# Earlier output eviction on VectorE and one common wait ahead of the MLP transposes in a convolutional spectral block

## The chip, the core and the metric

The kernel runs on one core of a Trainium2 chip. The time is the device time of one execution in microseconds. The engines work side by side, each through its own list of instructions in program order, and wait for one another on semaphores: TensorE (PE) for matmuls and transposes, VectorE (DVE), ScalarE (ACT), GpSimd (POOL), and SyncE (SP), which issues the DMAs.

## What is computed

The input x is 16 images of 56 x 56 with 64 channels in float32. First it is whitened over all 50176 pixels, then one block with a spectral filter and an MLP follows. Cut to what matters:

```python
def whiten(x, gamma, beta):
    f = x_flat - mean                     # 64 x 50176
    ff = (1 - EPS) * (f @ f.T / (n - 1)) + EPS * eye(64)
    inv_sqrt = solve_triangular(cholesky(ff), eye(64), lower=True)
    return (inv_sqrt @ f) * gamma + beta

def block(x):
    h = layer_norm(x, n1_g, n1_b)
    xf = rfft2(h, axes=(1, 2))            # 8 blocks of 8 channels
    o1 = relu(complex_matmul(xf, w1) + b1)
    o2 = softshrink(complex_matmul(o1, w2) + b2, 0.01)
    h = irfft2(o2) + h + x
    residual = h
    h = layer_norm(h, n2_g, n2_b)
    h = gelu(h @ mw1 + mb1) @ mw2 + mb2
    return h + residual
```

## The kernel before

A first stage computes the covariance and its factor. After it the 16 images are handled as 8 pairs, each with 112 image rows on the partitions. Step i is a software pipeline over three pairs: it carries pair i through the spectral filter (forward transform over the width `dft_w`, `layer_1`, `layer_2`, inverse transforms `inv_w` and `inv_h`), it carries pair i-1 through the MLP in seven slices of eight image columns each (`mlp`), and it whitens and normalizes pair i+1 (`whiten`, `ev_whiten`, `ln1_*`, `dft_h`). The order of the instructions of every engine is written out by hand in a function `step` for that engine. Data go from engine to engine through eight PSUM banks. A counter in a semaphore says how many results an engine has read out (evicted), and whoever writes into a bank again waits for the count at which its last reader was done.

The names that matter here, on TensorE:

- `layer_1` (L1104) writes eight results; banks 4, 5, 6, 7, 1, 2, 4, 5 in this order. ScalarE reads out numbers 0, 1, 2, 4 and 6 (L1363), VectorE numbers 3, 5 and 7 (L716), with two instructions for each, all into o_g.
- `transpose_n` (L1173) turns the normalized tile n2 (its name in the trace is n) for the MLP of pair i-1. Slice 0 waits for the first half of `multiply_rstd` (L671) on VectorE, and for the output of the pair before to be evicted.
- `whiten` (L1047) makes the seven whitening chunks of pair i+1 in banks 0, 1, 2, 0, 1, 2, 0; chunk 0 is made earlier, chunks 1 and 2 at the place of the change, chunks 3 to 6 inside slice 0 of the MLP. Chunk 3 needs bank 0, which `ev_whiten` (L707) of chunk 0 frees.
- `mlp_in` (L1183) and `mlp_out` (L1192) are the two layers of the MLP, and `turn_out` (L1201) transposes a slice of the result. The last slice of pair i-2 is carried over into step i: `mlp_out` stands at its start and `turn_out` behind the second group of `dft_w`.

On ScalarE, `ev_n2` (L1378) copies the transposed tile to n2T once the layer-1 evictions are done. On VectorE, `ln2_stats` (L626) takes the statistics of seven image columns in seven instructions, `ln2` is a chain of 14 small instructions (L646 to L494) and the first half of `multiply_rstd`, and `ev_mlp` (L742) adds the residual to a slice of the MLP's output and puts it into oslice, from where it is stored. On GpSimd, the residual of the next pair is begun in three parts (L433), each after the `ev_mlp` that last read its buffer; `add_h` (L448) follows, after the first half of `multiply_rstd`.

Of the kernel before, what the change touches and what calls it, by code (L numbers as in the profile page):

```python
# [47 lines left out]
SLICES = 7  # L48
# [4 lines left out]
S1, S2, L1, L2, INVW, FIN, B_CHUNKS = 0, 8, 16, 24, 32, 40, 48  # L53
# [13 lines left out]
B_READERS = [("act",)] * B_CHUNKS  # L67
# [7 lines left out]
def b_done(who, k):  # L75

    return sum(who in readers for readers in B_READERS[:k + 1])


B_ACT, B_DVE = (b_done(who, B_CHUNKS - 1) for who in ("act", "dve"))  # L80
# [110 lines left out]
def build(nc, x, consts, params, out):  # L191
# [5 lines left out]
    with ExitStack() as ctx:  # L197
# [3 lines left out]
        def sem(name):  # L201
            return ctx.enter_context(nc.semaphore(name))
# [94 lines left out]
        b_act, b_dve = sem("b_act"), sem("b_dve")  # L297
# [58 lines left out]
        with nc.Block() as block:  # L356
# [130 lines left out]
            def _(dve):  # L487
# [248 lines left out]
                def ev_mlp(i, s):  # L736
                    k = CH_MLP[i].at["out", s]
                    dve.wait_ge(pe_c, i * C_CHUNKS + k + 1)
                    uses = 4 if s % 2 == 0 else 3
                    if s >= 2 or i > 0:  # L740
                        dve.wait_ge(stored[s % 2], 32 * (i * uses + s // 2))
                    nc.vector.tensor_tensor(  # L742
                        oslice[:, s % 2, :].rearrange("p (w h j) -> p w h j", h=2, j=CH),
                        bank[CH_MLP[i].bank[k]].rearrange("p (w h j) -> p w h j", h=2, j=CH),
                        rf[i % 2][:, s * SW * C:(s + 1) * SW * C].rearrange("p (w j h) -> p w h j", h=2, j=CH),
                        ALU.add).then_inc(c_dve, 1)
# [18 lines left out]
                def step(i, ahead, behind):  # L765
                    def slice_(s, e0, e1, e2, e3):

                        e0()
                        e1()
                        e2()  # L770
                        if behind and s > 0:
                            ev_mlp(i - 1, s - 1)
                        e3()

                    def next_(what, *args):
                        if ahead:
                            what(i + 1, *args)

                    def whitened_next(*ks):
                        if i > 0:  # L780
                            next_(ev_whiten, ks)

                    def stats_next(*parts):
                        if i > 0:
                            next_(ln1_stats, parts)

                    if behind:
                        for k in range(4, 8):
                            ln2_stats(i - 1, k)
                        ln2(i - 1)  # L790
                        if i > 1:
                            ev_mlp(i - 2, SLICES - 1)
                    ev_layer_1(i)
                    if i == 0:
                        folded_weights()
                    if behind:
                        multiply_rstd(i - 1, 1)
                    whitened_next(0, 1, 2)
                    slice_(0, lambda: whitened_next(3, 4), lambda: whitened_next(5),
                           lambda: whitened_next(6), lambda: stats_next(0))  # L800
                    slice_(1, lambda: ev_layer_2(i, [0]), lambda: (ev_layer_2(i, [1]), stats_next(1)),
                           lambda: ev_layer_2(i, [2]), lambda: (ev_layer_2(i, [3]), stats_next(2)))
                    slice_(2, lambda: (ev_layer_2(i, [4]), stats_next(3)),
                           lambda: (ev_layer_2(i, [5]), stats_next(4)),
                           lambda: ev_layer_2(i, [6]), lambda: (ev_layer_2(i, [7]), stats_next(5)))
                    slice_(3, lambda: stats_next(6, 7), lambda: next_(mean_rstd, 0),
                           lambda: next_(ln1_subtract, 0), lambda: None)
                    slice_(4, lambda: next_(ln1_rstd, 0), lambda: next_(ln1_subtract, 1),
                           lambda: next_(ln1_rstd, 1), lambda: None)
                    if i == 0:  # L810
                        ev_inv_h(0, range(8))
                        for k in range(4):
                            ln2_stats(0, k)
                        return
                    slice_(5, lambda: ev_inv_h(i, [0, 1]), lambda: None, lambda: ev_inv_h(i, [2, 3]), lambda: None)
                    if ahead:
                        slice_(6, lambda: ev_inv_h(i, [4, 5]), lambda: (ln2_stats(i, 0), ln2_stats(i, 1)),
                               lambda: ev_inv_h(i, [6, 7]), lambda: (ln2_stats(i, 2), ln2_stats(i, 3)))
# [46 lines left out]
            def _(pe):  # L865
# [162 lines left out]
                def whiten(i, ks):  # L1028

                    pe.wait_ge(*((a_act, i * 7 + 7) if i > 0 else (x0_ready, 1)))  # L1030
                    if i == 1:
                        pe.wait_ge(whitened, 7)
                    if i == 2:
                        pe.wait_ge(whitened, 2 * 7)
                    for k in ks:
                        if i > 2 and k == 0:
                            pe.wait_ge(b_dve, (i - 2) * B_DVE + b_done("dve", FIN + 5))
                        if i > 1 and 0 < k < 3:
                            who = B_READERS[L1 + 3 + k][0]
                            pe.wait_ge(*((b_act, (i - 1) * B_ACT + b_done("act", L1 + 3 + k)) if who == "act"  # L1040
                                         else (b_dve, (i - 1) * B_DVE + b_done("dve", L1 + 3 + k))))
                        if i > 1 and k > 2:
                            pe.wait_ge(whitened, i * 7 + k - 2)
                        t = bank[(FIRST_WHITEN, SECOND_WHITEN, WHITEN)[min(i, 2)][k]]
                        for j in range(4):
                            w = 4 * k + j
                            last = nc.tensor.matmul(t[:, j * 128:(j + 1) * 128], xT[:, w * RP:(w + 1) * RP],  # L1047
                                                    wy[:], start=(i > 0), stop=True, skip_group_check=(i == 0))
                        last.then_inc(pe_a, 1)
# [168 lines left out]
                def step(i, ahead, ahead2, behind):  # L1218
# [30 lines left out]
                    layer_1(i, [2, 4, 6])  # L1249
                    if i == 0:  # L1250
                        folded_weights()
                    if behind:
                        transpose_n(i - 1, 0)
                    if ahead and i > 0:
                        whiten(i + 1, [1, 2])

                    pe.wait_ge(b_act, i * B_ACT + b_done("act", L2 - 1))
                    pe.wait_ge(b_dve, i * B_DVE + b_done("dve", L2 - 1))
                    slice_(0, whiten_next)
                    slice_(1, and_x(1, lambda j: layer_2(i, j)))  # L1260
                    slice_(2, and_x(2, lambda j: layer_2(i, 4 + j)))
# [366 lines left out]
```

## Time and profile before

| | |
|---|---|
| median of 3 runs | 788.0 us (786.13, 788.0, 792.25) |
| the profiled execution | 792.25 us, of it 790.5 us in the span of the trace |
| mean granted TensorE clock | 0.981 of 2.4 GHz |
| busy: TensorE matmuls, VectorE, ScalarE, GpSimd | 93%, 72%, 49%, 36% of the span |

The span is the time between the first and the last instruction of the trace, in which all the stretches below are counted. A step takes about 79 us; step 1 begins near 202 us and the others follow (the place of the change in step 3 is at 375 us, in step 7 at 689 us). A line number is that of the kernel before.

### The profile page before, as it was taken

The numbers are of one execution on the slowest core, as the hardware profiler recorded it, in microseconds if no ns is written. First come the engines' busy times: TensorE is split into PE (matmuls) and PEld (weight loads), VectorE is DVE, ScalarE is ACT, GpSimd is POOL, SyncE is SP. The second block draws the span as 40 slices with busy tenths as digits, with TensorE's granted clock in tenths as the row PEclk, the third lists the DMA queues.
The fourth block names the chain that finished last, engine by engine and source line by source line (L and its number), as shares of the span: only waits on it lengthen the run. The fifth ranks groups of instructions, "written<-read, shape, count | busy, mean of one in ns | idle before, by whom it ended". The sixth has DMA issues, their size and how long they took to land.

```text
span 790.5 us, 24576 instructions
## 1 busy us (share of the span) xinstructions
PE 736.1 (93%) x10489; PEld 495.7 (63%) x10489; DVE 566.4 (72%) x1845; ACT 390.5 (49%) x709; POOL 287.0 (36%) x158
## 2 busy tenths in 40 slices
PE   6988999788789999999999999999999999899887
PEld 5986557666566667666766677567766666557333
DVE  4566998869978587858785878587858794942741
ACT  0012004643746564656465646564656445645365
POOL 7000000771763356235623562356235624552000
PEclk9898999999999999999999999999999999989999
DMA  9974000203000400040004000300000000001001
GB/s 242 245 173 145 3 2 19 68 2 83 3 2 25 118 27 2 27 115 27 2 29 114 26 3 30 111 27 6 30 27 26 8 31 25 26 14 34 22 32 66
DMA packets 11069, 39.83 MB, mean 50 GB/s; under 512 B 1954, under 2 KB 2082, under 8 KB 9506
## 3 DMA queue, kind: packets, MB, share of 16 engines
q1 hardware_dynamic: 10962, 38.27, 17.1%
q8 instruction: 83, 1.36, 0.7%
q14 instruction: 24, 0.20, 0.1%
HBM read 25.42 MB, written 12.85 MB: 48 GB/s over the span
## 4 chain that ended last, share of the span: by engine, by line
PE 74%; DVE 17%; ACT 5%; issue 3%; DMA 0%; ACTq 0%; DVEq 0%
PE psum L1192 11%; PE psum L1183 10%; PE psum L1120 7%; PE psum L1131 6%; PE psum L1160 5%; PE psum L880 4%; PE psum L1047 4%; PE psum L1087 3%; DVE stats L626 3%; ACT o_g L1363 3%; PE psum L1173 3%; PE psum L931 3%; PE psum L1201 3%; DVE n L671 3%; PE psum L1104 3%
## 5 line engine op out<-in xcount | busy, mean ns | idle before, releaser
L1386 ACT ACTIVATE hid<-psum,hbias 128x448 f32<-128x448 f32 x224 | 123.9, 635 | 78.6 <-PE psum L1183 78.6
L459 POOL TENSOR_TENSOR p_y<-layer,clamped 128x512 f32<-128x512 f32 x64 | 75.9, 1186 | 90.9 <-DVE clamped L733 90.9
L438 POOL TENSOR_TENSOR hbuf<-hbuf,prm 128x896 f32<-128x896 f32 (+1 forms) x29 | 53.5, 1847 | 148.2 <-PE psum L1071 148.2
L1183 PE MATMUL psum<-n2T,mw1s 64*128 64x448 f32 x448 | 103.0, 577 | 3.0 <-ACT o_g L1363 2.2
L1192 PE MATMUL psum<-hid,prm 128*64 128x448 f32 x448 | 96.3, 552 | 3.3 <-DVE oslice L742 3.2
L433 POOL TENSOR_TENSOR rbuf<-ybuf,prm 128x512 f32<-128x512 f32 (+2 forms) x10 | 32.5, 3246 | 157.2 <-DVE hbuf L852 129.1
L727 DVE TENSOR_TENSOR layer<-psum,prm 128x512 f32<-128x512 f32 x64 | 40.4, 631 | 41.0 <-PE psum L1120 41.0
L1120 PEld LDWEIGHTS psum<-w2s,o_g 128*64 128x64 f32 x1856 | 60.1, 138 | 15.3 <-issue 11.2
L1131 PEld LDWEIGHTS psum<-cst,p_y 128*128 128x128 f32 x512 | 61.2, 192 | 10.6 <-issue 6.3
L1120 PE MATMUL psum<-w2s,o_g 128*64 128x64 f32 x1856 | 66.1, 224 | 1.6 <-ACT o_g L1363 1.2
L1131 PE MATMUL psum<-cst,p_y 128*128 128x112 f32 x512 | 66.6, 277 | 0.5 <-DVE layer L727 0.5
L1192 PEld LDWEIGHTS psum<-hid,prm 128*64 128x64 f32 x448 | 27.3, 136 | 60.4 <-issue 42.7
L1047 PE MATMUL psum<-wy,xT 128*128 128x128 f32 x448 | 56.1, 279 | 8.9 <-DVE ybuf L707 5.4
L1183 PEld LDWEIGHTS psum<-n2T,mw1s 64*128 64x128 f32 x448 | 41.2, 191 | 32.7 <-issue 23.9
L1047 PEld LDWEIGHTS psum<-wy,xT 128*128 128x128 f32 x448 | 52.1, 192 | 15.1 <-issue 12.4
L1160 PE MATMUL psum<-o_g,cst 58*128 58x448 f32 x256 | 55.5, 554 | 2.9 <-DVE rbuf L755 1.5
L1104 PE MATMUL psum<-p_y,w1s 64*128 64x435 f32 (+1 forms) x256 | 52.8, 541 | 4.5 <-ACT o_g L1363 3.9
L626 DVE BATCH_NORM_STATS2 stats<-ybuf 128x6 f32<-128x64 f32 x392 | 52.9, 207 | 0.9 <-ACT ybuf L1476 0.7
L1395 ACT ACTIVATE mlp_t<-psum,prm 128x448 f32<-128x448 f32 x56 | 35.5, 634 | 36.6 <-PE psum L1192 35.1
L1341 ACT COPY u_r<-psum 120x464 f32<-120x464 f32 x64 | 31.5, 551 | 42.9 <-PE psum L1071 42.8
L931 PE MATMUL psum<-cst 64*64 64x128 f32 x714 | 49.9, 307 | 0.4 <-issue 0.4
L1363 ACT ACTIVATE o_g<-psum,prm 64x435 f32<-64x435 f32 (+1 forms) x80 | 49.3, 617 | 1.3
(138 smaller groups left out, 1338.0 us busy)
## 6 DMA issues: line engine op xcount, KB each, us to landing
xin<-x_dram SPq DMA_DIRECT2D x8, 1568.0 KB, 8.7
out_dram<-oslice SPq DMA_DIRECT2D x112, 112.0 KB
ybuf<-x_dram SPq DMA_DIRECT2D x2, 1568.0 KB, 18.4
fbuf<-x_dram SPq DMA_DIRECT2D x2, 1568.0 KB, 21.5
xin<-x_dram SPq DMA_DIRECT2D x4, 392.0 KB, 5.6
n<-x_dram SPq DMA_DIRECT2D x1, 1568.0 KB, 26.2
n<-x_dram SPq DMA_DIRECT2D x4, 392.0 KB, 18.9
prm<-params_dram SPq DMA_DIRECT2D x1, 742.0 KB, 4.1
```

Source lines behind the costliest of these rows:

```text
L459: nc.gpsimd.tensor_tensor(yk, a, b, ALU.subtract).then_inc(y_ready, 1)
L626: last = nc.vector.bn_stats(stats[:, w, :], src[:, w * C:(w + 1) * C])
L931: nc.tensor.matmul(t[cols, 128:128 + 128], ident[rows, 0:C], ident[rows, 0:128], start=True, stop=True, skip_group_check=True)
L1047: last = nc.tensor.matmul(t[:, j * 128:(j + 1) * 128], xT[:, w * RP:(w + 1) * RP], wy[:], start=(i > 0), stop=True, skip_group_check=(i == 0))
L1104: one = nc.tensor.matmul(t[b][:, 0:(z - a) * KF], w1s[C * b:C * b + C, 256 * s + 128 * half:256 * s + 128 * half + 128], p_v[C * b:C * b + ...
L1120: last = nc.tensor.matmul(t[C * r:C * r + C, j * C:j * C + C], o_g[:, at:at + C], w2s[:, 128 * half + C * r:128 * half + C * r + C], start ...
L1131: last = nc.tensor.matmul(t[:, j * 112:j * 112 + 112], y_v[:, 4 * k + j, :], cc("invw"), start=True, stop=True)
L1160: one = nc.tensor.matmul(t[d][:, 0:7 * C], cc("invh")[rows, RP * m:RP * m + RP], g[rows], start=(m == 0), stop=(m == 1))
L1183: nc.tensor.matmul(t[:, 0:4 * ROWS], mw1s[C * v:C * v + C, HH * m:HH * m + HH], n2T[C * v:C * v + C, s % 2, :], start=True, stop=True).the ...
L1192: last = nc.tensor.matmul(t[C * v:C * v + C, 0:4 * ROWS], pp("mw2")[:, C * m:C * m + C], hid[:, s % 2, m, v, :], start=(m == 0), stop=(m = ...
L1363: last = nc.scalar.activation(dst, src, ACT.Relu, bias=bias)
L1386: nc.scalar.activation(hid[:, s % 2, m, v, :], bank[CH_MLP[i].bank[k]][:, 0:4 * ROWS], ACT.Gelu, bias=hbias[:, m:m + 1]).then_inc(c_act, 1)
```

## The change

On VectorE, `ev_mlp` of the last slice of pair i-2 stood behind all four remaining statistics of pair i-1 and behind `ln2`; now it stands behind the first of the four. On TensorE, chunks 1 and 2 of the whitening waited each for the layer-1 eviction that frees its bank, and the wait for all layer-1 evictions stood in front of slice 0 of the MLP; now this common wait stands ahead of `transpose_n`, and the two single waits are left out. The matmuls of TensorE stand in the same order as before.

```diff
--- before.py
+++ after.py
@@ -785,11 +785,12 @@
                             next_(ln1_stats, parts)
 
                     if behind:
-                        for k in range(4, 8):
+                        ln2_stats(i - 1, 4)
+                        if i > 1:
+                            ev_mlp(i - 2, SLICES - 1)
+                        for k in range(5, 8):
                             ln2_stats(i - 1, k)
                         ln2(i - 1)
-                        if i > 1:
-                            ev_mlp(i - 2, SLICES - 1)
                     ev_layer_1(i)
                     if i == 0:
                         folded_weights()
@@ -1035,10 +1036,6 @@
                     for k in ks:
                         if i > 2 and k == 0:
                             pe.wait_ge(b_dve, (i - 2) * B_DVE + b_done("dve", FIN + 5))
-                        if i > 1 and 0 < k < 3:
-                            who = B_READERS[L1 + 3 + k][0]
-                            pe.wait_ge(*((b_act, (i - 1) * B_ACT + b_done("act", L1 + 3 + k)) if who == "act"
-                                         else (b_dve, (i - 1) * B_DVE + b_done("dve", L1 + 3 + k))))
                         if i > 1 and k > 2:
                             pe.wait_ge(whitened, i * 7 + k - 2)
                         t = bank[(FIRST_WHITEN, SECOND_WHITEN, WHITEN)[min(i, 2)][k]]
@@ -1249,13 +1246,13 @@
                     layer_1(i, [2, 4, 6])
                     if i == 0:
                         folded_weights()
+
+                    pe.wait_ge(b_act, i * B_ACT + b_done("act", L2 - 1))
+                    pe.wait_ge(b_dve, i * B_DVE + b_done("dve", L2 - 1))
                     if behind:
                         transpose_n(i - 1, 0)
                     if ahead and i > 0:
                         whiten(i + 1, [1, 2])
-
-                    pe.wait_ge(b_act, i * B_ACT + b_done("act", L2 - 1))
-                    pe.wait_ge(b_dve, i * B_DVE + b_done("dve", L2 - 1))
                     slice_(0, whiten_next)
                     slice_(1, and_x(1, lambda j: layer_2(i, j)))
                     slice_(2, and_x(2, lambda j: layer_2(i, 4 + j)))
```

On TensorE at the start of step 2, from the last layer-1 group to the MLP, the rows of the kernel before (p_y is what layer 1 reads, n the tile that is transposed, wy the whitening matrix; a name behind "waits" is a semaphore: b_act and b_dve count the evictions of the filter by ScalarE and VectorE):

```order
L1104 MATMUL psum<-p_y,w1s 128x406 [waits b_act]
L1104 MATMUL psum<-p_y,w1s 128x406 x3
L1173 MATMUL psum<-cst,n 128x128 [waits n2_ready]
L1173 MATMUL psum<-cst,n 128x128 x3
L1047 MATMUL psum<-wy,xT 128x128 [waits b_act,whitened,a_act]
L1047 MATMUL psum<-wy,xT 128x128 x3
L1047 MATMUL psum<-wy,xT 128x128 [waits b_dve]
L1047 MATMUL psum<-wy,xT 128x128 x3
L1183 MATMUL psum<-n2T,mw1s 128x448 [waits c_act,b_dve,b_act]
L1183 MATMUL psum<-n2T,mw1s 128x448 x3
L1047 MATMUL psum<-wy,xT 128x128 [waits whitened,a_act]
```

And the same place in the changed kernel:

```order
L1101 MATMUL psum<-p_y,w1s 128x406 [waits b_act]
L1101 MATMUL psum<-p_y,w1s 128x406 x3
L1170 MATMUL psum<-cst,n 128x128 [waits n2_ready,b_dve,b_act]
L1170 MATMUL psum<-cst,n 128x128 x3
L1044 MATMUL psum<-wy,xT 128x128 [waits whitened,a_act]
L1044 MATMUL psum<-wy,xT 128x128 x7
L1180 MATMUL psum<-n2T,mw1s 128x448 [waits c_act]
L1180 MATMUL psum<-n2T,mw1s 128x448 x3
L1044 MATMUL psum<-wy,xT 128x128 [waits whitened,a_act]
```

The waits for b_act and b_dve have moved from the whitening chunks and the MLP up to the first transpose of n; behind it the whitening chunks wait only for whitened and a_act.

On VectorE at the start of step 2, from the last eviction of the inverse transform (fbuf) over the statistics to the first small operations, the difference (- before, + changed):

```order
 L755 TENSOR_TENSOR fbuf<-psum,fbuf 128x28x16 x2
 L742 TENSOR_TENSOR oslice<-psum,rbuf 128x512
-L626 BN_STATS stats<-fbuf 128x6 x42
+L626 BN_STATS stats<-fbuf 128x6 x21
+L742 TENSOR_TENSOR oslice<-psum,rbuf 128x512
+L626 BN_STATS stats<-fbuf 128x6 x21
 L646 TENSOR_TENSOR small<-stats 128x56
 L647 SCALAR_TENSOR_TENSOR small<-stats 128x56
```

The eviction to oslice of the pair before last now stands in the middle of the 42 statistics, with 21 on either side.

The place that it left, after the small operations, between the first half of the multiply (n) and the layer-1 evictions (o_g):

```order
 L494 SCALAR_TENSOR_TENSOR small<-small 128x56
 L671 TENSOR_TENSOR n<-fbuf,small 128x1792
-L742 TENSOR_TENSOR oslice<-psum,rbuf 128x512
 L716 TENSOR_SCALAR o_g<-psum,prm 64x15x29 x2
 L716 TENSOR_SCALAR o_g<-psum,prm 64x14x29 x4
```

The layer-1 evictions follow the multiply directly.

## Rows read from the trace of the kernel before

**Rows 1.** The page, part 1: busy us, share of the span, instructions.

```profile
PE 736.1 (93%) x10489; PEld 495.7 (63%) x10489; DVE 566.4 (72%) x1845; ACT 390.5 (49%) x709; POOL 287.0 (36%) x158
```

**Rows 2.** Windows: length, then busy us of each engine (instructions), granted clock, DMA share, GB/s.

```profile
215.00:225.00 10.00, 6.68 (x48) 5.33 (x49) 9.48 (x13) 5.91 (x10) 9.16 (x4) 1.00 0.01 2
...
302.00:369.00 67.00, 66.76 (x1008) 45.36 (x1006) 47.99 (x181) 37.53 (x69) 26.02 (x16) 1.00 0.16 47
```

**Rows 3.** Timeline of TensorE, start of step 3: start, duration, line, tiles, count, idle before.

```profile
365.73 0.66 PE L1201 MATMUL psum<-cst,mlp_t 128*128 128x128 f32 x4
...
373.38 1.63 PE L1104 MATMUL psum<-p_y,w1s 64*128 64x406 f32 x8 [0.49 <-ACT o_g L1363]
374.95 0.66 PE L1173 MATMUL psum<-cst,n 128*128 128x128 f32 x4
375.92 2.02 PE L1047 MATMUL psum<-wy,xT 128*128 128x128 f32 x16 [0.32 <-ACT o_g L1363]
377.87 1.78 PE L1183 MATMUL psum<-n2T,mw1s 64*128 64x448 f32 x8
380.51 2.02 PE L1047 MATMUL psum<-wy,xT 128*128 128x128 f32 x16 [0.86 <-DVE ybuf L707]
```

**Rows 4.** Timeline of VectorE over the same place.

```profile
360.07 0.68 DVE L742 TENSOR_TENSOR oslice<-psum,fbuf 128x512 f32<-128x512 f32 x1
360.67 5.41 DVE L626 BATCH_NORM_STATS2 stats<-rbuf 128x6 f32<-128x64 f32 x42
366.11 0.26 DVE L646 TENSOR_TENSOR small<-stats 128x56 f32<-128x56 f32 x1
...
369.45 2.02 DVE L671 TENSOR_TENSOR n<-rbuf,small 128x1792 f32<-128x1792 f32 x1
371.39 0.68 DVE L742 TENSOR_TENSOR oslice<-psum,fbuf 128x512 f32<-128x512 f32 x1
372.11 2.68 DVE L716 TENSOR_SCALAR o_g<-psum,prm 64x435 f32<-64x435 f32 x4
...
376.39 3.25 DVE L671 TENSOR_TENSOR n<-rbuf,small 128x1792 f32<-128x1792 f32 x1
379.68 1.89 DVE L707 TENSOR_TENSOR ybuf<-psum,prm 128x512 f32<-128x512 f32 x3
```

**Rows 5.** Timeline of ScalarE over the same place.

```profile
377.04 0.53 ACT L1378 COPY n2T<-psum 128x448 f32<-128x448 f32 x1
```

**Rows 6.** Timeline of GpSimd over the same place.

```profile
372.15 1.27 POOL L433 TENSOR_TENSOR fbuf<-ybuf,prm 128x512 f32<-128x512 f32 x1 [8.38 <-DVE oslice L742]
```

**Rows 7.** Timeline of TensorE, start of step 1.

```profile
213.30 1.63 PE L1104 MATMUL psum<-p_y,w1s 64*128 64x406 f32 x8 [0.49 <-ACT o_g L1363]
215.82 0.66 PE L1173 MATMUL psum<-cst,n 128*128 128x128 f32 x4 [0.89 <-DVE n L671]
...
222.80 2.02 PE L1047 MATMUL psum<-wy,xT 128*128 128x128 f32 x16 [1.11 <-DVE ybuf L707]
```

**Rows 8.** Timeline of VectorE, start of step 1.

```profile
215.80 4.01 DVE L716 TENSOR_SCALAR o_g<-psum,prm 64x435 f32<-64x435 f32 x6
```

**Rows 9.** Timeline of TensorE, start of step 7.

```profile
678.53 0.66 PE L1201 MATMUL psum<-cst,mlp_t 128*128 128x128 f32 x4
...
691.27 2.74 PE L1183 MATMUL psum<-n2T,mw1s 64*128 64x448 f32 x8 [2.18 <-ACT o_g L1363]
...
695.67 3.35 PE L1183 MATMUL psum<-n2T,mw1s 64*128 64x448 f32 x8 [0.62 <-ACT n2T L1378]
```

**Rows 10.** Timeline of VectorE, start of step 7.

```profile
686.15 4.01 DVE L716 TENSOR_SCALAR o_g<-psum,prm 64x435 f32<-64x435 f32 x6
```

**Rows 11.** Timeline of TensorE in the MLP behind step 7.

```profile
759.68 0.66 PE L1173 MATMUL psum<-cst,n 128*128 128x128 f32 x4 [2.26 <-DVE n L671]
760.26 3.28 PE L1183 MATMUL psum<-n2T,mw1s 64*128 64x448 f32 x8
```

**Rows 12.** Windows of TensorE there: length, busy us (instructions), granted clock, DMA share, GB/s.

```profile
760.00:764.00 4.00, 4.00 (x16) 0.57 0.02 4
```

## The prediction, made before the changed kernel ran

> **What bounds the kernel now.** I read the page first. TensorE's matmuls fill 93% of the span [rows 1]. The windows then say where the missing part lies: in the middle of a step nothing is left to win (66.76 of 67 us busy), while 10 us at the first boundary hold only 6.68 us [rows 2]. So time is lost at the boundaries between steps and during start and end. Whatever delays TensorE at a boundary is paid in full, because the following 67 us have no idle time to absorb it; whatever delays another engine in mid-step costs nothing until TensorE waits for it.
>
> The timeline of the boundary of step 3 is the pattern for steps 2 to 6, which repeat to a few hundredths. TensorE ends the last layer-1 group at 373.38 + 1.63 = 375.01, transposes n2 (the tile called n) at 374.95 with no wait, waits 0.32 for a ScalarE eviction, whitens chunks 1 and 2 from 375.92, starts the MLP's first layer at 377.87, and waits 0.86 for VectorE's whitening eviction until chunk 3 at 380.51 [rows 3]. VectorE runs 42 statistics from 360.67, fifteen or so small operations, half of the multiply by rstd (to 371.39), oslice of the pair before (371.39), then its three layer-1 evictions as six instructions (from 372.11, over when the next begins at 376.39), then the second half of the multiply and the whitening evictions [rows 4]. It is almost never idle there. ScalarE has its layer-1 evictions out when it copies n2T at 377.04 [rows 5].
>
> **Part one: oslice in front of 21 of the statistics.** VectorE works strictly in program order, so what counts is when the moved instruction can run. It needs the output transposes of the last slice, which TensorE makes at 365.73 to 366.39 [rows 3]. VectorE would come to it after 21 of the 42 statistics: 5.41 us for 42 is 0.129 each, so at 360.67 + 2.71 = 363.38 [rows 4]. It must then stand still until 366.45, 3.07 us, with the other 21 statistics, the small operations, the multiply, the layer-1 evictions and the whitening evictions all queued behind it. In the kernel before the same instruction stood where its input had been ready for 5 us.
>
> From the end of the transposes the chain is: 0.06 to start, 0.60 for oslice (spacing from 360.07 to 360.67), 2.72 for 21 statistics, 3.34 for the small operations (366.11 to 369.45), 1.94 for the multiply (369.45 to 371.39) [rows 4]. That is 8.66, so the layer-1 evictions begin at 375.05 instead of 372.11. All their inputs are there by then, since TensorE finished at 375.01, so the six run in one piece, 4.01 us as in step 7 [rows 10], and end at 379.06 instead of just before 376.39: 2.7 later.
>
> **Part two: all layer-1 evictions awaited before the transposes.** Before, TensorE used the time in which they ended for 0.66 us of transposes and 2.02 of whitening [rows 3]; only the whitening chunks waited, each for the one eviction that freed its bank. Now TensorE stands from 375.01 until the last VectorE eviction, 379.06, plus 0.13 for the hand-over (the first whitening eviction, 379.68 + 0.70, ended 0.13 before chunk 3 started, [rows 3, 4]): 379.19. From the first transpose to chunk 3 come 0.65 (374.95 to 375.92 less the wait of 0.32), 1.95 (to 377.87) and 1.78 (to 380.51 less the wait of 0.86), 4.38 in sum, so chunk 3 starts at 383.57. VectorE ends its second half multiply, at most 3.25, at 382.31 and the first whitening eviction near 383.0, so this wait of 0.86 is gone: it is not a second cost. ScalarE's copy of n2T (0.53) lies beside the two whitening chunks. Step boundary: 383.57 - 380.51 = **3.06** later, five times: 15.3 us.
>
> The two parts are not additive. With part two alone TensorE would wait for ScalarE's 377.04, transpose at about 377.1 and reach chunk 3 at 381.5: 1.0. Part one alone would hold chunk 3 by VectorE's whitening eviction, near 383.1: 2.6. Removing the two waits of whitening costs and gains nothing, since the new wait covers both.
>
> **The first and the last boundary.** In step 1 there is no older output, so only part two acts. The layer-1 evictions end at 215.80 + 4.01 = 219.81 [rows 8]; TensorE was free at 214.93, had its transposes at 215.82 and chunk 3 at 222.80 [rows 7]. Now: 219.94 + 4.38 = 224.32, **1.5** later. In step 7 nothing is whitened. The output transposes end at 678.53 + 0.66 = 679.19 [rows 9]; plus 8.66 and 4.01 gives 691.86 for the evictions (before 686.15 + 4.01 = 690.16, [rows 10]). Transposes at 691.99, 0.66 for them, some 0.8 for the copy of n2T that nothing hides now: the MLP starts at 693.5 instead of 691.27, **2.2** later.
>
> At an unchanged clock the sum is 1.5 + 15.3 + 2.2 = 19.0 us.
>
> **The clock.** TensorE would now stand still 4.2 us in one piece at each of boundaries 2 to 6 and 5.0 at the first. In the steps the trace has two places where it stood over 2 us: after 2.18 us [rows 9] and after 2.26 us [rows 11] the granted clock fell from 2.4 to 1.2 GHz within a few matmul groups; four microseconds around the second fall average 0.57 [rows 12]. The shorter gaps of step 1 (0.89 and 1.11 among them, 6.68 of 10 us busy) left it at 1.00 [rows 2, 7]. So gaps of 4.2 and 5.0 fall on the far side of what the trace shows. The price: eight matmuls of the MLP take 1.78 at full clock [rows 3]; the short fall stretches one such group to 3.28, plus 1.5 [rows 11]; the long one stretches two, to 2.74 and 3.35, plus 2.5 [rows 9]. I take 2.0, the middle, because a fall of either length may follow and part of it may pass while TensorE is still idle. Six boundaries: 12 us. Boundary 7 has its fall already. Bounds for this term: 0 (no fall) and 6 x 2.5 = 15.
>
> The Trainium skill, "TensorE: Matmul & The Clock Gate", section "What's actually happening", says that the throttled state is the default and only activity releases it; by its "Terms" the loss is the throttled time x (1 - 4/8). An estimate by that page: the fall of 3.4 us (0.86 of four microseconds, from the mean of 0.57) costs 1.7, six of them 10 us, against 12 by the rows. The same rule would add nothing at boundary 7.
>
> Sum: 19.0 + 12 = **31.0 us**. The profiled execution took 792.25 (span 790.5), so it would take about 823.3; the median of the three runs is 788.0, and 788.0 + 31.0 = **819**. The two other runs lay 4 to 6 us lower than the profiled one, so a few microseconds of the base are uncertain.
>
> **Rivals.**
> - *No fall of the clock.* For: step 1 keeps full clock with 3 us of idle in pieces. Against: both single gaps over 2 us were followed by one. 788 + 19.0 = 807.
> - *Only part two bites.* If the output transposes were done when VectorE comes to oslice, VectorE would keep its times. Then 1.5 + 5 x 1.0 + about 0.8 in step 7 = 7.3: 795. Against: the order of TensorE up to those transposes is the same, and they end 3.0 us after VectorE's arrival.
> - *Not slower: GpSimd is served earlier.* Its residual start (1.27) waits for oslice until 372.15 [rows 6]. If oslice came early at no cost, GpSimd's long addition could be over sooner, the second half multiply would take 2.02 as the first does instead of 3.25 [rows 4], and the wait of 0.86 would vanish in five steps: 788 - 4.3 = 784. It decides only if VectorE reaches oslice later than 366.4 anyway; by rows it reaches it at 363.4. The long addition also waits for the first half multiply, which comes later now.
> - *GpSimd collides with the small operations.* Its 1.27 us now start near 367.1 and end near 368.4, 1.4 us before the small operations begin at 369.77. If they met, each boundary with a released GpSimd step (2 to 7) could lose up to 1.27: 7.6, or 827. The Trainium skill, "SBUF — State Buffer", section "Who interferes with whom", has an operation with two SBUF inputs fully blocked while GpSimd holds the shared pair; by that rule too the loss is at most the GpSimd instruction, 1.27 us a step. The row here that bears on it, 3.25 against 2.02, shows a loss of 1.2 under GpSimd.
>
> **How the numbers follow.** Forecast (both parts, clock falls) 0.66; no fall 0.18; collision 0.04; only part two 0.09; not slower 0.03. The predicted time is the forecast's, 819. The range runs from the no-fall case less 3 us of base, 804, to the dearer falls (819 + 3) or part of a collision and some of the base, 827; it leaves out the cases at 795 and 784. A measurement of this kernel tells about 1% (8 us) from no change. Slower by more than that: 0.66 + 0.18 + 0.04, and a hair of the 795 case, 0.89. Within 1%: 0.10. Faster: 0.01.
>
> **What the profile after would show.** VectorE idle about 3.1 us before oslice at boundaries 2 to 6, released by the output transposes, with 21 statistics on either side, and about 1.8 us at boundary 7. VectorE's six layer-1 evictions in one piece of 4.01. TensorE idle 4.2 us before the transposes of n, released by VectorE's o_g; the waits of whitening chunks 1 and 3 gone. A clock of 0.50 for 3 to 7 us behind boundaries 1 to 6. Mid-steps as busy as now. The forecast is wrong if VectorE does not stand still before oslice (then 795), or if the clock stays at 1.00 behind gaps of 4 us (then 807).

## The result: 3.9% slower, and the profile after

| | before | changed |
|---|---|---|
| median | 789.95 us (4 runs, 786.13 to 792.25) | 820.65 us (4 runs, 819.47 to 822.56) |
| ratio, 95% interval | | 1.0389 [1.0361, 1.0416] |
| profiled execution, its span | 792.25, 790.5 us | 819.82, 818.0 us |
| mean granted clock | 0.981 | 0.957 |

The forecast was 819, range 804 to 827. (The median of before was 788.0 when the forecast was made; a further run moved it to 789.95. The kernel before ran again beside the experiments: the ratios of E1 to E4 are to 13 executions with median 790.11 us, those of E5 to E8 to 17 with median 789.40 us.) The line numbers behind L860 have shifted: transposes of n L1170, whitening L1044, MLP L1180 and L1189, output transposes L1198.

TensorE at the start of step 3 of the changed kernel, the place of [rows 3]; columns are start, duration, line, tiles, count and idle time with its releaser:

```profile
372.49 0.66 PE L1198 MATMUL psum<-cst,mlp_t 128*128 128x128 f32 x4
...
380.14 1.63 PE L1101 MATMUL psum<-p_y,w1s 64*128 64x406 f32 x8 [0.49 <-ACT o_g L1360]
386.06 1.09 PE L1170 MATMUL psum<-cst,n 128*128 128x128 f32 x4 [4.28 <-DVE o_g L716]
386.94 3.04 PE L1044 MATMUL psum<-wy,xT 128*128 128x128 f32 x16
389.91 1.77 PE L1180 MATMUL psum<-n2T,mw1s 64*128 64x448 f32 x8
391.62 2.05 PE L1044 MATMUL psum<-wy,xT 128*128 128x128 f32 x16
```

The reader is to see one gap where there were two small ones: 4.28 us before the transposes of n, released by VectorE's o_g. The waits ahead of the whitening chunks (0.32 and 0.86 in [rows 3]) are gone. Behind the gap the same matmuls are slow: the transposes 1.09 instead of 0.66, the sixteen of whitening 3.04 instead of 2.02.

VectorE over the same place, to be laid beside [rows 4]:

```profile
366.84 0.68 DVE L742 TENSOR_TENSOR oslice<-psum,fbuf 128x512 f32<-128x512 f32 x1
367.44 2.75 DVE L626 BATCH_NORM_STATS2 stats<-rbuf 128x6 f32<-128x64 f32 x21
373.19 0.69 DVE L742 TENSOR_TENSOR oslice<-psum,fbuf 128x512 f32<-128x512 f32 x1 [3.00 <-PE psum L1198]
373.79 2.75 DVE L626 BATCH_NORM_STATS2 stats<-rbuf 128x6 f32<-128x64 f32 x21
376.57 0.26 DVE L646 TENSOR_TENSOR small<-stats 128x56 f32<-128x56 f32 x1
...
379.89 2.02 DVE L671 TENSOR_TENSOR n<-rbuf,small 128x1792 f32<-128x1792 f32 x1
381.95 4.01 DVE L716 TENSOR_SCALAR o_g<-psum,prm 64x435 f32<-64x435 f32 x6
385.99 2.05 DVE L671 TENSOR_TENSOR n<-rbuf,small 128x1792 f32<-128x1792 f32 x1
388.07 1.51 DVE L707 TENSOR_TENSOR ybuf<-psum,prm 128x512 f32<-128x512 f32 x2
```

The 42 statistics are cut in two, and before oslice VectorE stands still for 3.00 us, until the output transposes (372.49 + 0.66 = 373.15) are done. The rest of the chain has the durations of before. Only the second half of the multiply is different, 2.05 instead of 3.25.

The granted clock in windows of the changed kernel, behind the gaps of steps 1 and 3 and then in mid-step 3 (length, busy us of each engine with its instructions, clock, DMA share, GB/s):

```profile
218.00:222.00 4.00, 3.85 (x19) 3.88 (x19) 3.48 (x4) 1.81 (x2) 4.00 (x2) 0.50 0.02 4
386.00:390.00 4.00, 3.94 (x22) 3.85 (x22) 3.42 (x3) 0.53 (x1) 4.00 (x3) 0.60 0.00 0
390.00:394.00 4.00, 4.00 (x29) 2.98 (x30) 1.68 (x3) 2.21 (x4) 2.10 (x2) 1.00 0.00 0
400.00:450.00 50.00, 50.00 (x684) 33.37 (x682) 34.91 (x112) 27.99 (x51) 20.11 (x12) 1.00 0.20 57
```

The clock is back at 1.00 by 390, and mid-step has no idle time, as before.

**Where the 27.5 us of span went.** One measure serves for all kernels: the time from the end of the last layer-1 group (the start of the x8 row of 64x406 plus its duration) to the start of whitening chunk 3; in step 7, which whitens nothing, to the start of the first `mlp_out`. In step 3 of before that is 380.51 - 375.01 = 5.50, of the changed kernel 391.62 - 381.77 = 9.85. The columns E1 to E7 are the experiments below; each value is from the one profiled execution.

| step | before | changed | E1 | E2 | E3 | E4 | E5 | E6 | E7 |
|---|---|---|---|---|---|---|---|---|---|
| 1 | 7.87 | 10.89 | 8.34 | 11.40 | 6.57 | 9.04 | 6.48 | 11.09 | 7.59 |
| 2 | 5.51 | 10.99 | 7.18 | 7.73 | 5.50 | 8.34 | 4.56 | 6.13 | 4.86 |
| 3 | 5.50 | 9.85 | 7.18 | 6.14 | 5.52 | 8.35 | 4.57 | 7.73 | 4.87 |
| 4 | 5.50 | 10.82 | 7.19 | 7.73 | 5.51 | 8.35 | 4.56 | 6.14 | 4.86 |
| 5 | 5.49 | 9.75 | 7.18 | 6.13 | 5.50 | 8.35 | 4.57 | 7.76 | 4.87 |
| 6 | 5.51 | 10.77 | 7.17 | 7.72 | 5.49 | 8.34 | 4.56 | 7.72 | 4.87 |
| 7 | 10.46 | 12.06 | 9.04 | 12.18 | 9.19 | 10.32 | 8.19 | 11.20 | 9.22 |

Before to changed, the seven differences are 3.02, 5.48, 4.35, 5.32, 4.26, 5.26 and 1.60, in sum 29.3 us. The stage ahead of step 1 happened to be 1.8 us shorter in this execution (its layer 1 ends at 213.13 instead of 214.93). 29.3 - 1.8 = 27.5, the whole difference of the spans. (The medians lie further apart, 30.7 us: the profiled execution of before was the slowest of its four.)

Steps 2 to 6 repeat to a few hundredths wherever the clock stays up. Step 1 doesn't: before, E1, E3 and E7 have the same order there and show 7.87, 8.34, 6.57 and 7.59, so a difference of 1 us in step 1 between two executions says little. In step 7 the clock fell in the profiled execution of before (10.46) and not in E5's (8.19, after the same gap), so the column "before" has the price of a fall in it there.

### The profile page after: what moved, and what is told of

It is laid out like the page before. It is cut to its first block, busy times and chain, and to the rows that moved or that the text cites. A ratio compares the mean times of both kernels' runs of the same rounds, so it can differ in the third digit from the quotient of the medians.

```text
span 818.0 us, 24571 instructions
## 1 busy us (share of the span) xinstructions
PE 746.0 (91%) x10489; PEld 505.7 (62%) x10489; DVE 560.2 (68%) x1845; ACT 390.2 (48%) x709; POOL 286.6 (35%) x158
## 4 chain that ended last, share of the span: by engine, by line
PE 72%; DVE 22%; issue 3%; ACT 2%; DMA 0%; ACTq 0%; DVEq 0%
PE psum L1180 11%; PE psum L1189 11%; PE psum L1117 6%; PE psum L1128 6%; PE psum L1044 6%; PE psum L1157 5%; DVE stats L626 5%; PE psum L1170 4%; PE psum L881 4%; PE psum L1198 3%; PE psum L932 3%; DVE o_g L716 3%; PE psum L1025 2%; PE psum L1068 2%; PE psum L1084 2%
## 5 line engine op out<-in xcount | busy, mean ns | idle before, releaser
L1180 PE MATMUL psum<-n2T,mw1s 64*128 64x448 f32 x448 | 102.9, 577 | 1.4 <-ACT n2T L1375 1.4
L1189 PE MATMUL psum<-hid,prm 128*64 128x448 f32 x448 | 96.5, 553 | 3.3 <-DVE oslice L742 3.2
L1170 PE MATMUL psum<-cst,n 128*128 128x128 f32 x224 | 38.8, 300 | 34.0 <-DVE o_g L716 30.1
L1044 PE MATMUL psum<-wy,xT 128*128 128x128 f32 x448 | 64.2, 305 | 0.7 <-ACT xT L1332 0.7
L1189 PEld LDWEIGHTS psum<-hid,prm 128*64 128x64 f32 x448 | 27.4, 137 | 59.9 <-issue 42.8
L1044 PEld LDWEIGHTS psum<-wy,xT 128*128 128x128 f32 x448 | 60.8, 218 | 5.4 <-issue 4.1
L1180 PEld LDWEIGHTS psum<-n2T,mw1s 64*128 64x128 f32 x448 | 41.1, 193 | 31.9 <-issue 25.2
L1375 ACT COPY n2T<-psum 128x448 f32<-128x448 f32 x56 | 29.9, 534 | 53.7 <-PE psum L1170 53.7
L1170 PEld LDWEIGHTS psum<-cst,n 128*128 128x128 f32 x224 | 26.7, 152 | 45.7 <-issue 35.6
## 6 DMA issues: line engine op xcount, KB each, us to landing
ybuf<-x_dram SPq DMA_DIRECT2D x2, 1568.0 KB, 16.8
```

The costliest lines, as they stand in the source:

```text
L1170: last = nc.tensor.transpose(t[:, j * RP:(j + 1) * RP], n2[:, w * 128:w * 128 + 128], ident)
L1180: nc.tensor.matmul(t[:, 0:4 * ROWS], mw1s[C * v:C * v + C, HH * m:HH * m + HH], n2T[C * v:C * v + C, s % 2, :], start=True, stop=True).the ...
L1189: last = nc.tensor.matmul(t[C * v:C * v + C, 0:4 * ROWS], pp("mw2")[:, C * m:C * m + C], hid[:, s % 2, m, v, :], start=(m == 0), stop=(m = ...
```

## The experiments

The theory was: VectorE stands still in front of output transposes that are not there yet and so delivers the layer-1 evictions late; TensorE, sent to wait for all of them in one piece, stands still over 4 us; and the clock falls behind that. The rivals are that one part alone makes the loss, that the place of oslice costs by its neighbours (GpSimd), and that the fallen clock costs nothing of its own.

### E1: VectorE's part alone

```diff
-                        for k in range(4, 8):
+                        ln2_stats(i - 1, 4)
+                        if i > 1:
+                            ev_mlp(i - 2, SLICES - 1)
+                        for k in range(5, 8):
                             ln2_stats(i - 1, k)
                         ln2(i - 1)
-                        if i > 1:
-                            ev_mlp(i - 2, SLICES - 1)
```

> VectorE's part of the change alone: oslice behind the first of the four statistics, TensorE's waits as in the kernel before. Theory (VectorE stands still 3.0 us for the output transposes and everything behind it comes 2.7 us late): VectorE still waits 3.0 us at boundaries 2 to 6, its six layer-1 evictions end 2.7 us later, but TensorE meets this in pieces: about 1.1 us before whitening chunk 2, 0.3 before the MLP, 1.0 to 2.0 before chunk 3. Chunk 3 comes 1.5 us later if the second half multiply takes the 2.05 us seen in the changed kernel, 2.6 if it takes 3.25; in step 7 0.7. Sum 8 to 14 us: 798 to 804, and the clock should stay up at most boundaries because no piece is over 2 us. Rival (the loss of the change lies in TensorE's hoisted wait, VectorE's stall is hidden): 790, no difference.

Measured: 797.81 us, ratio 1.0100 [1.0062, 1.0139]. TensorE at the start of step 3:

```profile
376.23 0.66 PE L1174 MATMUL psum<-cst,n 128*128 128x128 f32 x4 [0.20 <-DVE n L671]
376.93 1.13 PE L1048 MATMUL psum<-wy,xT 128*128 128x128 f32 x8
378.95 1.16 PE L1048 MATMUL psum<-wy,xT 128*128 128x128 f32 x8 [0.88 <-DVE o_g L716]
380.32 1.86 PE L1184 MATMUL psum<-n2T,mw1s 64*128 64x448 f32 x8 [0.22 <-issue]
383.20 2.02 PE L1048 MATMUL psum<-wy,xT 128*128 128x128 f32 x16 [1.01 <-DVE ybuf L707]
```

The same stall of 3.00 us stood on VectorE, but TensorE met it as 0.20, 0.88, 0.22 and 1.01 us, with whitening and the MLP in between. Chunk 3 came 1.68 later (7.18 against 5.50; 1.5 were expected), five times 8.4 us, and the clock stayed up at all seven boundaries. In step 7, too, it stayed up, behind a gap of 3.04 us:

```profile
699.84 1.86 PE L1184 MATMUL psum<-n2T,mw1s 64*128 64x448 f32 x8 [3.04 <-DVE o_g L716]
```

So step 7 was 1.42 shorter than in the profiled execution of before, where it fell. The rival that hides the stall falls.

### E2: TensorE's part alone

```diff
                     layer_1(i, [2, 4, 6])
                     if i == 0:
                         folded_weights()
+                    pe.wait_ge(b_act, i * B_ACT + b_done("act", L2 - 1))
+                    pe.wait_ge(b_dve, i * B_DVE + b_done("dve", L2 - 1))
                     if behind:
                         transpose_n(i - 1, 0)
```

(with the two single waits in `whiten` and the common one in front of slice 0 left out, as in the change).

> TensorE's part of the change alone: the common wait for all layer-1 evictions ahead of the transposes, VectorE's order as in the kernel before. Theory: TensorE waits for ScalarE's last layer-1 eviction, 2.1 us in one piece at boundaries 2 to 6 (4.3 in the changed kernel), chunk 3 comes 1.0 us later, step 1 loses 3.0 as in the changed kernel and step 7 0.8: 8.8 us, 799. If the clock falls behind 2.1 us too, as it did behind 2.18 and 2.26, five more falls of 1 to 2.3 us: up to 807. Rival (the whole loss is the hoisted wait): 820.

Measured: 801.41 us, ratio 1.0133 [1.0092, 1.0174], between the two numbers expected. TensorE at the start of step 2 and then of step 3:

```profile
300.52 0.66 PE L1169 MATMUL psum<-cst,n 128*128 128x128 f32 x4 [2.06 <-ACT o_g L1359]
301.01 3.09 PE L1043 MATMUL psum<-wy,xT 128*128 128x128 f32 x16
304.03 2.23 PE L1179 MATMUL psum<-n2T,mw1s 64*128 64x448 f32 x8
```

```profile
381.65 0.66 PE L1169 MATMUL psum<-cst,n 128*128 128x128 f32 x4 [2.06 <-ACT o_g L1359]
382.14 1.95 PE L1043 MATMUL psum<-wy,xT 128*128 128x128 f32 x16
384.02 1.77 PE L1179 MATMUL psum<-n2T,mw1s 64*128 64x448 f32 x8
```

The same gap of 2.06 us, released by ScalarE as expected, is followed by a slow group of whitening in step 2 (3.09) and by a full-rate one in step 3 (1.95). In the table this is the alternation of 7.73 and 6.13: three of five boundaries had a fall, each worth 1.6 us. So at a gap of this length the clock may fall or not. Without a fall chunk 3 came 0.63 later than in the kernel before (6.13 against 5.50), where 1.0 was expected. The rest of the loss lies in step 1, with a gap of 5.47 us, and step 7: they were 3.5 and 1.7 us longer than before, each with a fall.

### E3: oslice behind all statistics

```diff
                         for k in range(4, 8):
                             ln2_stats(i - 1, k)
-                        ln2(i - 1)
                         if i > 1:
                             ev_mlp(i - 2, SLICES - 1)
+                        ln2(i - 1)
```

> Kernel before, with oslice moved only to behind all the statistics, ahead of the small operations. VectorE gets there at 366.1, 0.3 us before the transposes end, so its stall should be 0.3 to 0.4 us. GpSimd's 1.27 us now fall on the small operations. Theory (what costs is standing still in front of data that are not there): 790, at most 3 us either way. Rival (collision with GpSimd costs up to 1.27 us a boundary): VectorE's small operations stretch from 3.3 to 4.6 us, and chunk 3 comes up to 1.3 us later at six boundaries, 790 + 8 = 798.

Measured: 789.05 us, ratio 0.9984 [0.9962, 1.0005]: no difference. VectorE in step 3:

```profile
365.45 0.69 DVE L742 TENSOR_TENSOR oslice<-psum,fbuf 128x512 f32<-128x512 f32 x1 [0.34 <-PE psum L1201]
366.05 0.25 DVE L646 TENSOR_TENSOR small<-stats 128x56 f32<-128x56 f32 x1
366.22 0.25 DVE L647 SCALAR_TENSOR_TENSOR small<-stats 128x56 f32<-128x56 f32 x1
366.39 1.31 DVE L651 SCALAR_TENSOR_TENSOR small<-small 128x56 f32<-128x56 f32 x1
367.74 0.22 DVE L656 SCALAR_TENSOR_TENSOR small<-small 128x56 f32<-128x56 f32 x1
```

and GpSimd:

```profile
366.22 1.42 POOL L433 TENSOR_TENSOR fbuf<-ybuf,prm 128x512 f32<-128x512 f32 x1 [3.41 <-DVE oslice L742]
```

The stall was 0.34, as expected. The collision is real: of the small operations one, L651, took 1.31 instead of the 0.21 that it takes in the changed kernel and ended when GpSimd's instruction did (366.22 + 1.42 = 367.64; the next small operation starts at 367.74). So the chain of small operations took 4.43 (366.05 to 370.48) instead of 3.34. The Trainium skill, "SBUF — State Buffer", section "Who interferes with whom", has the operation with two SBUF inputs fully blocked while GpSimd holds the shared pair; this row agrees. The 1.1 us did not reach TensorE, because another change made up for it. The layer-1 evictions ended 1.17 us later after TensorE's last layer-1 group than before (376.55 - 374.03 = 2.52 against 376.36 - 375.01 = 1.35), still in time for every wait. Behind them the second half multiply took 2.10 instead of 3.25, so the whitening evictions, which chunk 3 waits for, began as late after layer 1 as before (4.68 against 4.67). So the collision was not off TensorE's path: it used up what the shorter multiply would have given, as E7 shows below. The rival had the price right; that the sum came out at nothing is a cancellation, which the theory did not contain.

### E4: the gap filled with matmuls

```diff
+                    if i > 0:
+                        spare = free_c(i - 1, ("n2", 0))
+                        for _ in range(4):
+                            nc.tensor.matmul(spare[:, 0:448], ident, cst[:, 0:448], start=True, stop=True, skip_group_check=True)
                     pe.wait_ge(b_act, i * B_ACT + b_done("act", L2 - 1))
                     pe.wait_ge(b_dve, i * B_DVE + b_done("dve", L2 - 1))
```

on top of the changed kernel.

> The changed kernel, with four extra 128 x 128 x 448 matmuls on TensorE (about 3.8 us, on constants, into the bank that the transposes overwrite next, their result is not used) in the gap ahead of the hoisted wait at boundaries 1 to 7. Theory (the gap itself costs about 19 us and the fallen clock behind it about 10): the idle time is filled and the clock stays up, the transposes start when they did, and what comes behind them runs at full rate: 810. Rival (the fallen clock costs nothing that another engine would not cost anyway): 820.

Measured: 804.70 us, ratio to before 1.0177 [1.0154, 1.0200]; against the changed kernel 16 us less, where 10 were expected. TensorE in step 3:

```profile
374.75 1.63 PE L1101 MATMUL psum<-p_y,w1s 64*128 64x406 f32 x8 [0.48 <-ACT o_g L1364]
376.31 3.27 PE L1253 MATMUL psum<-cst 128*128 128x448 f32 x8
380.68 0.63 PE L1170 MATMUL psum<-cst,n 128*128 128x128 f32 x4 [1.09 <-issue]
381.15 1.95 PE L1044 MATMUL psum<-wy,xT 128*128 128x128 f32 x16
383.03 1.77 PE L1180 MATMUL psum<-n2T,mw1s 64*128 64x448 f32 x8
384.73 2.05 PE L1044 MATMUL psum<-wy,xT 128*128 128x128 f32 x16
```

The extra matmuls run from 376.31 and end 1.09 us before the transposes start; these start 4.30 us after layer 1 (380.68 - 376.38), as in the changed kernel (386.06 - 381.77 = 4.29). So nothing moved except the rate: whitening takes 1.95 instead of 3.04. Over boundaries 2 to 6 that is 10.44 on average against 8.35, 2.09 each; at boundary 1 1.85; at boundary 7 1.74. In sum 14.0 us. I had expected 10 because I counted from the transposes to chunk 3 against 4.38 us, the spacings of [rows 3]; the filled kernel does it in 4.05 (380.68 to 384.73). A further 1.6 us came from the last MLP. There both kernels have a gap of 2.25 us, first the changed kernel:

```profile
787.30 0.66 PE L1170 MATMUL psum<-cst,n 128*128 128x128 f32 x4 [2.25 <-DVE n L671]
787.88 2.71 PE L1180 MATMUL psum<-n2T,mw1s 64*128 64x448 f32 x8
```

and the filled one:

```profile
772.39 0.66 PE L1170 MATMUL psum<-cst,n 128*128 128x128 f32 x4 [2.25 <-DVE n L671]
772.98 1.77 PE L1180 MATMUL psum<-n2T,mw1s 64*128 64x448 f32 x8
```

Same gap, 2.71 against 1.77 for the eight matmuls behind it: a fall in one execution, none in the other, as in E2. The fallen clock has a price of its own, and that rival falls.

### E6 and E7: the output transposes 2.2 us earlier

```diff
                     dft_w(i, 0)
+                    if i > 1:
+                        turn_out(i - 2, SLICES - 1)
                     if ahead and i > 0:
                         whiten(i + 1, [0])
                     dft_w(i, 1)
-                    if i > 1:
-                        turn_out(i - 2, SLICES - 1)
```

E6 is this on top of the changed kernel, E7 on top of E1.

> The changed kernel, with the last output transposes of the older pair moved on TensorE from behind the second group of the width transform to behind the first, 2.2 us earlier. Theory (the stall on VectorE is the distance between its arrival and these transposes): it stands still 0.9 us instead of 3.0, its layer-1 evictions end 2.2 us earlier, just before ScalarE's, so TensorE's gap shrinks from 4.3 to 2.1 us as in the kernel with TensorE's part alone, and the time should be that kernel's, 801. Rival (the place of the oslice eviction costs by something else, such as its neighbours): 815 to 820.

> VectorE's part of the change alone, with the same output transposes 2.2 us earlier on TensorE; TensorE's waits are those of the kernel before. Theory: VectorE's stall shrinks to 0.9 us, layer-1 evictions end near 376.9 in the time of the kernel before, early enough for every wait of TensorE; the second half multiply takes 2.05 instead of 3.25, so chunk 3 comes 0.6 us earlier than in the kernel before: 787. Rival (the stall is not what cost the 8 us of VectorE's part alone): 798.

Measured: E6 801.44 us, ratio 1.0162 [1.0129, 1.0195]; E7 787.25 us, ratio 0.9971 [0.9949, 0.9992]. VectorE in E7, step 3:

```profile
361.64 0.69 DVE L742 TENSOR_TENSOR oslice<-psum,fbuf 128x512 f32<-128x512 f32 x1 [0.82 <-PE psum L1202]
362.25 2.75 DVE L626 BATCH_NORM_STATS2 stats<-rbuf 128x6 f32<-128x64 f32 x21
...
368.36 2.03 DVE L671 TENSOR_TENSOR n<-rbuf,small 128x1792 f32<-128x1792 f32 x1
370.42 4.01 DVE L716 TENSOR_SCALAR o_g<-psum,prm 64x435 f32<-64x435 f32 x6
374.46 2.09 DVE L671 TENSOR_TENSOR n<-rbuf,small 128x1792 f32<-128x1792 f32 x1
```

The stall is 0.82 us. This is the run that settles the cause of VectorE's part: with the instruction at the very same place in its order, E1's loss of 1% turns into a gain at the edge of what can be told. What costs is not the place but the distance to the data. Chunk 3 comes 0.63 earlier than before (4.87 against 5.50): the evictions end 0.5 later after layer 1 and the second half multiply is 1.16 shorter. The earlier transposes alone, with VectorE's order of before, were not run, so what they would do by themselves is not shown. E6 gives E2's time (801.4) as expected; its boundaries 2 to 6 show E2's two values, near 6.13 twice and near 7.73 three times.

### E5 and E8: two versions faster than both

E5 changes the kernel before. On VectorE the whitening evictions of chunks 0 and 1 go ahead of the second half multiply:

```diff
                     if behind:
+                        whitened_next(0, 1)
                         multiply_rstd(i - 1, 1)
-                    whitened_next(0, 1, 2)
+                        whitened_next(2)
+                    else:
+                        whitened_next(0, 1, 2)
```

> Kernel before, with the whitening evictions of chunks 0 and 1 on VectorE put ahead of the second half of the multiply by rstd. Theory (TensorE's wait before whitening chunk 3 is for the eviction of chunk 0, which stands behind that half multiply for no reason of data, and mid-steps have no idle time, so what a boundary gains is kept): the wait of 0.86 us at boundaries 2 to 6 and of 1.1 at boundary 1 goes, 5.4 us: 784.6. Rival (the wait is only handed on, to chunk 5 or to the transposes that need the second half): 790.

E8 is E5 with two extra matmuls (`fill_in`, as in E4) in each of the two gaps over 2 us (the definition of `fill_in` is left out here):

```diff
+                    if last_pair(i):
+                        pe.wait_ge(b_dve, i * B_DVE)
+                        fill_in(bank[BANK_X], 2)
                     pe.wait_ge(b_act, i * B_ACT + b_done("act", L2 - 1))
...
+                        if s == 1:
+                            pe.wait_ge(b_dve, PAIRS * B_DVE)
+                            fill_in(bank[1], 2)
                         if s < SLICES - 2:
                             transpose_n(i, s + 2)
```

> The kernel with chunks 0 and 1 evicted first, plus two extra 128 x 128 x 448 matmuls (1.6 us, on constants, result not used) in each of TensorE's two gaps of over 2 us: in step 7 ahead of the MLP, and in the last MLP ahead of the transposes that wait for the second half multiply. Theory (a fall of the clock behind these gaps costs 3.0 and 1.6 us and is avoided by filling them): 784.6 - 4.6 = 780. Rival (the falls there cost nothing, the path runs through ScalarE and VectorE): 784.6.

Measured: E5 784.04 us, ratio 0.9939 [0.9907, 0.9970]; E8 780.26 us, ratio 0.9894 [0.9856, 0.9932]. TensorE in E5, step 3, where chunk 3 follows the MLP without a wait:

```profile
370.51 2.02 PE L1050 MATMUL psum<-wy,xT 128*128 128x128 f32 x16 [0.32 <-ACT o_g L1366]
372.47 1.78 PE L1186 MATMUL psum<-n2T,mw1s 64*128 64x448 f32 x8
374.18 2.05 PE L1050 MATMUL psum<-wy,xT 128*128 128x128 f32 x16
```

The boundaries fell from 5.50 to 4.56, a little more than the 0.86 of the wait. E8's gain over E5, 3.8 us in the medians, is about the 4.6 expected, but their runs overlap (E5 780.26 to 789.17, E8 779.37 to 784.92). In step 7 the profiled execution of E5 kept its clock without being filled:

```profile
682.25 1.86 PE L1186 MATMUL psum<-n2T,mw1s 64*128 64x448 f32 x8 [2.19 <-ACT o_g L1366]
```

That gap of 2.19 us is the gap of 2.18 in [rows 9] again, with 1.86 for the eight matmuls behind it instead of 2.74. In the last MLP the clock fell in E5's profiled execution and not in E8's; first E5, then E8:

```profile
749.09 3.28 PE L1186 MATMUL psum<-n2T,mw1s 64*128 64x448 f32 x8
```

```profile
750.26 1.77 PE L1186 MATMUL psum<-n2T,mw1s 64*128 64x448 f32 x8
```

So the extra matmuls should keep off falls that otherwise come in some executions. That they keep off all of them is not shown: one of E8's five executions took 784.92 us at a mean clock of 0.984, the other four 779.37 to 781.07 at 0.988 to 0.990. Neither of the two places was timed by itself.

## Why the prediction held, and what in it was off

- *VectorE stands still before oslice.* Forecast 3.07 us, measured 3.00; 21 statistics on either side; the six evictions in one piece of 4.01. At boundary 7 the forecast was 1.8, measured 1.76. E7 shows that the distance to the transposes is the cause.
- *TensorE's gap.* Forecast 4.2 us at boundaries 2 to 6 and 5.0 at the first; measured 4.28 in step 3 and 5.03 in step 1 (3.62 in step 7). The waits of the whitening chunks are gone.
- *The loss at an unchanged clock.* E4 shows it, boundary by boundary: 8.35 - 5.50 = 2.85 where 3.06 was forecast, and 9.04 - 7.87 = 1.17 where 1.5 was. For boundaries 1 to 6 that is 15.4 us against 16.8. Step 1 can't be told so finely, as the table shows. At the others the term was too large because of the 4.38 from the transposes to chunk 3, which E4 does in 4.05: without a wait between them, a group starts up to 0.16 before the end shown for the one ahead (whitening at 381.15, the transposes' end at 380.68 + 0.63 = 381.31), and the spacings of [rows 3], with the waits taken off, lack this overlap.
- *The clock.* Forecast: six more falls at 2.0 us, 12 us. Measured: all six came, and E4 gives 5 x 2.09 + 1.85 = 12.3. A single fall cost 1.4 to 1.5 us (steps 3 and 5, 9.8 in the table), 1.85 (step 1) or 2.4 to 2.65 (steps 2, 4 and 6, 10.8 to 11.0) over the 8.35 or 9.04 of E4; that the middle of two rows met their mean, 2.05, is luck with the mix. The Trainium skill, "TensorE: Matmul & The Clock Gate", section "Terms", puts the loss at the throttled time x (1 - 4/8). The estimate of 10 us by it was too low here because every fall was taken to last 3.4 us.
- *Boundary 7.* Forecast 2.2, measured 1.6. Without falls it is 10.32 (E4) - 8.19 (E5, where the same gap had no fall) = 2.13, as forecast. The fall cost 2.27 in the profiled execution of before (10.46 - 8.19) and 1.74 in the changed kernel's; the forecast let the two cancel.
- *Second half multiply.* I took 3.25 as its bound from [rows 4]; it was 2.05. This missed size changed nothing in the sum, since TensorE came later than the whitening eviction, but it made the estimate for VectorE's part alone too high (2.6 a boundary in the prediction, 1.68 in E1).
- *The two parts.* This step missed. The prediction had the two parts cost less together (3.06 a boundary) than the sum of each alone (1.0 and 2.6). Measured at full clock they cost 0.63 (E2) and 1.68 (E1) alone and 2.85 (E4) together, which is more than their sum. With the clock the gap widens: E1 and E2 alone cost about 8 and 11 us, together 31. At boundaries 2 to 6 each alone leaves pieces of idle time up to 2.1 us; together they make one of 4.3, and behind each of these the clock fell. The forecast didn't rest on this step, since it summed the two parts together.
- *The total.* The forecast of 31.0 lies nearer to the 30.7 between the medians than its terms warrant: by the traces the boundaries lost 29.3, of which the start gave 1.8 back.
- *Rivals.* "No fall" would have given 807. "Only part two bites" has its own kernel in E2, and the stall excludes it. E2's 801 is above the 795 given for that case, because the clock fell there too. The collision with GpSimd did not occur in the changed kernel, as forecast: its small operations took 3.32 us (376.57 to 379.89), against 3.34 before. E3 shows that the price, 1.1 us a boundary, was sized right; in the changed kernel, whose TensorE waits for VectorE's last eviction, it would have come on top, but no run shows that.

## What to carry to other kernels

Before moving an instruction up in the list of an in-order engine, find in the trace when its input is ready and compare that with the time at which the engine would reach it; the difference is a stall for everything behind it. Here it was 3.00 us; moving the producer 2.2 us earlier left 0.82 (E7), and moving the consumer behind the other 21 statistics left 0.34 (E3). Leave waits at the single instruction that needs them: one common wait turns several pieces of idle time, with work between them, into one long gap. On TensorE a long gap is paid a second time through the clock, so price it from rows with a fall behind a gap, and try to fill it with spare matmuls where it can't be avoided (E4: 16 us).

## What the runs showed of the hardware

- The clock after a gap in these steps: after 3.62 to 5.47 us it fell every time (seven boundaries of the changed kernel, step 1 of E2 and of E6). After 3.04 us (E1, step 7) it stayed up, after 2.69 us (E6, step 7) it fell. After 2.06 to 2.26 us it sometimes fell and sometimes not, for the same instructions (three of five equal boundaries in E2 and in E6; the last MLP of the changed kernel and of E4). So the length of a gap alone does not decide it. The Trainium skill, "TensorE: Matmul & The Clock Gate", section "What's actually happening", explains the spread of where a transition lands by a monitor that runs free of the kernel's start; this agrees with it. It may also be behind the spread of 6 us in the runs of the kernel before: among the 17 executions beside E5 to E8, the fastest, 786.36 us, had a mean clock of 0.987 and the slowest, 792.06 us, 0.979; among E5's ten, 780.26 us had 0.989 and 789.17 us 0.977. So longer executions tend to be those with the lower clock. Most have no trace of their own, so which falls they had is not shown.
- The same VectorE multiply (128 x 1792, two SBUF inputs) beside the same GpSimd additions took 3.25 us in the kernel before and 2.05 to 2.10 in the changed kernel, E3 and E7. In the first case it started 376.39 - 373.55 = 2.8 us after the additions began, in the changed kernel and E3 about 4.0 us (385.99 - 382.00 and 376.58 - 372.59, from the timelines). Each of the four additions takes about 2.54 us (10.17 for four), so it started 0.3 us into the second one in the first case and 1.45 us into it in the other. The second was hardly slowed. The Trainium skill, "SBUF — State Buffer", section "Terms", has the shared pair held for the full instruction and the loser fully blocked. This fits the small operation in E3 and not these additions, by which the second multiply would have waited some 1.1 us for the addition under way (2.54 - 1.45); the measurement decides.
